# Products of 128 output rows written as two products of 64 output rows on the two column halves of TensorE

### What does this kernel compute?

```python
# first block, attention (per head): q and k are linear in the normalised input
q = (q_input.reshape(b * s, f) @ Wq).reshape(b, s, f, h)
k = (q_input.reshape(b * s, f) @ Wk).reshape(b, s, f, h)
qkt = jnp.einsum('bifh,bjfh->bijh', q, k)
...
# first block, experts: "up" is x @ W1, for each of 8 experts
for e in range(E):
    h = jax.nn.gelu(jnp.einsum('bsd,dh->bsh', xn, W1[e]) + b1[e], approximate=False)
    y_e = jnp.einsum('bsh,hd->bsd', h, W2[e]) + b2[e]
    y = y + y_e * w_full[..., e, None]
...
# second block, experts: three dense layers, the first is x @ W1
h = jnp.einsum('bfd,edh->bfeh', x, W1) + b1
h = jax.nn.relu(_bn(h, g1, be1, m1, v1))
h = jnp.einsum('bfeh,ehk->bfek', h, W2) + b2
```

### What was edited?

A new function writes each product as two, for the output rows 0 to 63 and 64 to 127. Each has a weight tile of 128 x 64 and the same 512 columns as its moving input, and writes its own half of the bank's partitions. The attention keys, the expert ups and the first dense products call it in place of `two_pass`.

```diff
+            def two_halves(bk, xs, name, lo):
+
+                a = SEG[name][0] + lo
+                for i, w in enumerate((whi, wlo)):
+                    for half in (0, 64):
+                        last = fmm(bk[half:half + 64, :], w[:, a + half:a + half + 64], xs, start=(i == 0), stop=(i == 1))
+                return last
...
-                    two_pass(bank_of(ck, "att", f"q{a}")[:, :], xs, "M", P * a, P * a + P, True
-                             ).then_inc(ring_full, 1)
+                    two_halves(bank_of(ck, "att", f"q{a}"), xs, "M", P * a).then_inc(ring_full, 1)
...
-                two_pass(bank_of(ck, "up", f"e{e}")[:, :], x16all[:, ck.c * CN:ck.c * CN + CN], "W1", H0 * e, H0 * e + H0,
-                         True).then_inc(ring_full, 1)
+                two_halves(bank_of(ck, "up", f"e{e}"), x16all[:, ck.c * CN:ck.c * CN + CN], "W1", H0 * e).then_inc(ring_full, 1)
...
-                two_pass(bank_of(ck, "one", f"p{k}")[:, :], xs, "U", P * k, P * k + P, True).then_inc(ring_full, 1)
+                two_halves(bank_of(ck, "one", f"p{k}"), xs, "U", P * k).then_inc(ring_full, 1)
```

### What did one profiled run look like?

One profiled execution on the slowest core, in us unless ns is written; L12 is line 12 of the kernel. 1 busy time (PEld: TensorE's weight loads), 2 busy tenths in 40 slices (PEclk: granted clock), 3 DMA queues, 4 the chain that ended last, 5 costly groups with the idle time before them and its releaser, 6 DMA issues.

```text
span 643.7 us, 14467 instructions
## 1 busy us (share of the span) xinstructions
PE 544.0 (84%) x5359; PEld 306.4 (48%) x5359; DVE 384.7 (60%) x1100; ACT 370.2 (58%) x730; POOL 289.4 (45%) x500
## 2 busy tenths in 40 slices
PE   3697647698899999869998999967994878999996
PEld 1264335465677777424343334435872554333332
DVE  1244553645755677336978767755786863556555
ACT  2124343285688888858676677724774754454551
POOL 9342344123566565455666666645223871500000
PEclk9955555697999999898999999967895658999999
DMA  9961121000000004022343153200000000001101
GB/s 182 189 149 34 33 66 49 1 2 2 2 4 2 4 3 138 2 81 79 93 116 119 56 180 115 95 2 1 4 4 0 2 2 0 16 18 24 26 17 34
DMA packets 45718, 31.30 MB, mean 49 GB/s; under 512 B 34160, under 2 KB 35920, under 8 KB 45648
## 3 DMA queue, kind: packets, MB, share of 16 engines
q1 hardware_dynamic: 44592, 29.68, 18.3%
q0 software_dynamic: 1056, 0.68, 0.6%
HBM read 25.90 MB, written 4.46 MB: 47 GB/s over the span
## 4 chain that ended last, share of the span: by engine, by line
PE 66%; POOL 9%; DVE 9%; ACT 8%; issue 5%; DMA 2%; SPq 1%; DVEq 0%; POOLq 0%; ACTq 0%
PE bank L1581 59%; POOL rstd L653 4%; POOL xcat L694 2%; ACT arena L914 2%; PE bank L1699 2%; DMA stage<-in_x_dram 2%; ACT xn L829 2%; ACT x16all L793 1%; PE bank L1719 1%; PE bank L2096 1%; POOL late L725 1%; DVE xn L1230 1%; DVE late L1375 1%; SPq L579 1%; DVE xn L1490 1%
## 5 line engine op out<-in xcount | busy, mean ns | idle before, releaser
L1581 PE MATMUL bank<-x16all,whi 128*128 128x512 f16 (+1 forms) x320 | 112.4, 385 | 3.2 <-ACT arena L914 2.0
L1581 PE MATMUL bank<-x16all,wlo 128*128 128x512 f16 (+1 forms) x320 | 111.1, 380 | 0.0
L914 ACT ACTIVATE arena<-bank,b1c,wscale 128x512 f32<-128x512 f32 x128 | 90.5, 782 | 10.3 <-PE bank L1581 10.2
L725 POOL TENSOR_TENSOR late<-late 128x512 f32<-128x512 f32 x48 | 60.9, 1268 | 58.8 <-DVE late L1375 58.8
L793 ACT ACTIVATE x16all<-bank 128x512 f16<-128x512 f16 (+1 forms) x64 | 38.5, 601 | 84.4 <-PE bank L1699 47.2
L1581 PE MATMUL bank<-arena,w 128*64 128x512 f32 x256 | 65.0, 621 | 4.3 <-DVE late L1375 4.3
L653 POOL TENSOR_TENSOR rstd<-rstd,minus_half 128x4 f32<-128x4 f32 x64 | 66.0, 1032 | 5.0
L1256 DVE COPY arena<-bank 128x512 f32<-128x512 f32 x80 | 52.7, 687 | 23.4 <-PE bank L1581 23.1
L1375 DVE SCALAR_TENSOR_TENSOR late<-bank,cols,stage 128x512 f32<-128x512 f32 x64 | 46.2, 738 | 25.0 <-issue 14.0
L1581 PEld LDWEIGHTS bank<-x16all,whi 128*128 128x128 f16 (+1 forms) x320 | 29.6, 104 | 65.5 <-ACT arena L914 23.8
L694 POOL TENSOR_TENSOR xcat<-xn,xcat 128x256 f16<-128x256 f32 x64 | 43.2, 681 | 30.3 <-ACT xcat L793 30.1
(11 more groups left out here) (233 smaller groups left out, 1019.0 us busy)
## 6 DMA issues: line engine op xcount, KB each, us to landing
stage<-expert_weights SPq DMA_DIRECT2D x128, 128.0 KB, 3.0
stage<-in_x_dram SPq DMA_DIRECT2D x8, 576.0 KB, 7.6
tokens<-late SPq DMA_DIRECT2D x8, 256.0 KB, 2.2
h<-tokens SPq DMA_DIRECT2D x8, 256.0 KB, 3.0
out_dram<-h SPq DMA_DIRECT2D x16, 128.0 KB, 2.0
arena<-in_L_ffn_W_dram SPq DMA_DIRECT2D x2, 256.0 KB
x32all<-in_L_attn_Wo_dram SPq DMA_DIRECT2D x2, 128.0 KB, 6.1
w<-in_L_ffn_W_dram POOLq DMA_DIRECT2D x1, 256.0 KB, 8.7
```

Source lines behind the costliest of these rows:

```text
L725: nc.gpsimd.tensor_tensor(y[:, 0, :], y[:, 0, :], y[:, k, :], ALU.add).then_inc(tree_step, 1)
L914: nc.scalar.activation(gbuf[:, ck.u, e, :], bank_of(ck, "up", f"e{e}")[:, :], ACT.Gelu, bias=b1c[:, e:e + 1], scale=scale_of(wscale, "W1") ...
L1581: return mm(out, lhsT, rhs, start=start, stop=stop)
```

### What were the times without the change?

| | |
|---|---|
| median of 3 runs | 644.93 us (644.89 to 646.15) |
| profiled execution | 645.54 us, span 643.7 us |
| mean granted clock of TensorE | 0.861 |
| TensorE matmul busy | 544.0 us, 84%, 5359 instructions |
| TensorE weight loads busy | 306.4 us, 48% |
| VectorE, ScalarE, GpSimd busy | 384.7, 370.2, 289.4 us |
| chain that ended last | 66% TensorE, 59% on the line of its products (L1581) |

### What was predicted before the run?

The prediction took TensorE as the bound (544.0 of 643.7 us busy). To 644.9 us it added 1.4 for attention and zero for steady pace, experts and dense layers, giving 646.3 us, range 643.2 to 649.5.

### What happened to the run time?

New time over old: 1.0073, so slower.

Over 20 runs of each, side by side, the kernel took 648.67 us with the change (median) and 643.53 us without; the ratio is 1.0073, with a 95% interval of 1.0054 to 1.0093, that is 4.7 us (3.5 to 6.0). The change makes the kernel slower.

A forecast was written before the change was run, and what follows sets the result against it.

The forecast's parts named there:

- The starting value: Whole kernel: the time without the change from which the prediction summed, 644.9 us.
- The pair of halves runs at the pace of the full product: Edited products on TensorE: a pair costs the same per column as a full product, so no change in steady pace.
- A change of shape costs about 0.10 us: TensorE, after transposes: a full product follows after 0.22 us, a 128 by 64 tile only after 0.32 us.
- Attention, one change more in some 14 chunks, 1.4 us: Attention, keys to transposes: they now change weight-tile shape, one change more in some 14 chunks, +1.4 us.
- Experts: one change leaves between up and down, one arrives before the ups, so zero: Expert stage: one shape change leaves between up and down, one arrives between transposes and up; put at zero.
- Dense layers: one leaves, one arrives, zero: Dense layers: one change of weight-tile shape leaves and one arrives, as in the experts; put at zero.
- The way to the other side: Expert and dense chunks: removed changes exposed, new ones hidden in waits; 3.2 us back, 643.1 us; chance of faster 0.16.

### Why was the prediction right in its direction and short in its size?

The kernel became slower by 4.7 us (3.5 to 6.0), from 643.53 to 648.67 us. **The main cause is one new change of weight-tile shape per expert chunk, between the up products (now 128 x 64) and the fold (128 x 128, the f32 product that sums over the expert pairs before VectorE adds the sum to `h`), on a piece of the loop that TensorE sets: it costs 0.22 us in each chunk, 2.85 us over 13 chunks of the profiled pair, of 4.5 in all.** With only the ups written as halves the chunk lost the same 0.22 us. With the fold written as halves in both kernels, full ups (unlike shapes) took 0.13 us more per chunk than halved ups (like shapes), so there the halved ups were the faster ones.

The forecast was 646.3 us, 1.4 above the kernel before, with a range of 643.2 to 649.5. The 648.67 us lie inside the range, but the stage with most of the loss had been put at zero and nothing in the sum led to the upper end; that the range held is in part luck. The starting value helped too: it was 644.9 us, and over 20 runs the kernel before took 643.53; from there the same sum with a range as wide would have ended at 648.1.

- *The pair of halves runs at the pace of the full product.* Right for these f16 products over 512 columns. Pairs start 0.21 us apart, and with the products split by columns instead (as many instructions, one shape) the kernel took 1.0006 of the time before (0.9981 to 1.0031). The text called the doubled products "512 product pairs"; they are 256 pairs, 512 products, and the sum did not use the number.
- *A change of shape costs about 0.10 us.* Right for f16 tiles: keys to transposes went from 0.22 to 0.32 us between starts. The Trainium skill, in "TensorEngine Tiling (Array Packing)", Key Properties, says "Mode switching requires drain"; the traces fit it, with 0.10 us lost where the next load is a f16 one. Too small for the fold, whose first load is a f32 one of 128 columns: 0.12 us more until its first matmul and 0.10 us more until its sum is there.
- *Attention, one change more in some 14 chunks, 1.4 us.* Right in mechanism and near in size: the pace rose from 7.91 to 8.03 us, and 10 chunks took 1.00 us more. With transposes and router as halves too, and the two changes gone, it fell to 7.82 us.
- *Experts: one change leaves between up and down, one arrives before the ups, so zero.* **This is the step that failed.** It counted places, not all of them, and did not ask which engine sets the time at each. The chunk is a loop: transposes to fourth up 1.74 us, held by ScalarE's copy and the bank it frees; fourth up to VectorE's add 1.48 us, TensorE's; add to the next transposes 5.61 us, through VectorE and GpSimd, the same in the kernel before, the kernel after and all six variants. The changes that left (downs to ups, ups to downs) were inside the 5.61 us and gave nothing. The one that arrived before the ups is inside the 1.74 us and cost nothing; with the transposes halved too, which takes it away again, the chunk took 9.08 us, no less than the 9.05 of the kernel after. The one that arrived between ups and fold was not in the count at all, and it alone is in TensorE's piece. Counted there at the 0.10 us that the prediction had for a change, 13 chunks give 1.3 us and a forecast of 647.6 us; at the 0.22 us that was measured they give 2.9 us and about 649 us.
- *Dense layers: one leaves, one arrives, zero.* Nearly: 0.04 to 0.05 us per chunk, 0.49 us in 11. The rows of the kernel before, first products, transposes back, second and third products, the next first ones:

```profile
578.10 0.38 PE L1581 MATMUL bank<-x16all,wlo 128*128 128x512 f16 x1
578.31 0.60 PE L2096 MATMUL bank<-consts,x32all 128*128 128x128 f32 x4
578.84 1.95 PE L1581 MATMUL bank<-arena,u 64*64 64x512 f32 x16
...
580.72 1.94 PE L1581 MATMUL bank<-stage,uo 128*64 128x512 f32 x8
582.59 0.39 PE L1581 MATMUL bank<-x16all,whi 128*128 128x512 f16 x1
```

and of the kernel after:

```profile
563.93 0.39 PE L1581 MATMUL bank<-x16all,wlo 128*64 128x512 f16 x2
564.25 0.66 PE L2102 MATMUL bank<-consts,x32all 128*128 128x128 f32 x4
564.83 1.95 PE L1581 MATMUL bank<-arena,u 64*64 64x512 f32 x16
566.71 1.94 PE L1581 MATMUL bank<-stage,uo 128*64 128x512 f32 x8
568.48 0.39 PE L1581 MATMUL bank<-x16all,whi 128*64 128x512 f16 x2
```

  From start to start, third to first products gained 0.10 us (1.87 to 1.77), first products to transposes lost 0.11 (0.21 to 0.32), and the transposes, again with a f32 load in the open, 0.05 (0.53 to 0.58). Here TensorE sets all of it, and the count by places holds.
- *The way to the other side: the changes taken away are exposed and the new ones hide.* It was the reverse in the experts. In the dense layers the one taken away was exposed, but so was the one that arrived.

Attention, the 13 expert chunks and the 11 dense chunks together lost 4.3 us. The other stretches of the profiled pair add 0.2 us in sum, from parts of both signs: the largest are 1.9 us lost up to the end of the experts and 1.5 us won back behind it, and what causes them stays open.

One habit of reading could have shown the loop beforehand. The chain of waits of the kernel before gives the expert chunks to TensorE, one piece of 7.01 us per 8.83, and names no wait of the transposes for GpSimd:

```profile
386.56 0.40 PE bank L1699 x4
...
386.98 0.60 ACT x16all L793
387.58 0.68 ACT arena L914
...
388.30 7.01 PE bank L1581 x34
...
395.39 0.40 PE bank L1699 x4
```

Yet the transposes start 0.26 us behind the end of `xcat` (394.46 + 0.67 = 395.13 to 395.39), exactly as in every run where the profile does name that wait. Since TensorE's earlier work had ended just as late, the chain went on along TensorE.

### What carries over to other kernels?

Halving the output rows of these f16 products over 512 columns cost nothing in pace and bought nothing; what it moves is the shape of the weight tile, and the neighbours decide: give work that follows work on TensorE one shape, or place the change of shape where another engine's wait covers it. Before counting such places, cut the chunk into the pieces between its cross-engine waits and price only those in a piece that TensorE sets; a saving of TensorE within a piece that VectorE or GpSimd sets was worth nothing here. A chain that reads as one engine can hide a tie: compare the start of an instruction with the end of every input it has.

### What did the runs show of the hardware that was not expected?

- Two f32 weight loads on the two column halves run at once. The fold as 8 matmuls with 128-column loads took 0.93 us from its first start to that of the next product (388.74 to 389.67), of which its own starts, 0.11 us apart, account for all but 0.09; as 16 with 64-column loads, behind halved ups, it took 0.46 us (391.89 to 392.35), and the two loads of a pair start less than 0.01 us apart. With full ups and the halved fold the 13 expert chunks took 2.7 us less than in the kernel before, of the 5.6 us between the two profiled executions. The other 2.9 us arise in the first 177 us, where no fold runs; their cause is open.
- A f16 load of 64 columns is no shorter than one of 128: 112 ns on average for the 64-column loads of `whi` in the kernel after, 100 ns for the 128-column ones before. The Trainium skill, "TensorEngine Tiling (Array Packing)", Restrictions, says that column tiling disables Fast Weight Load, and the two durations fit that; no run here separates it from other causes.
- The granted clock on record need not show in the work. From 40 to 104 us it is 0.50 (1.2 GHz) in the kernel before and 1.00 (2.4 GHz) in the kernel after, with 41.48 and 41.51 us of TensorE busy over the same 251 matmuls. Its products on `xn` start 0.11 us apart in both.
